# Two-norm block with attention scan and expert layer: second norm of chains 0 and 1 on ScalarE, late stages by halves of the tokens

**Profile.** One profiled execution on the slowest core, in us unless ns is written; L12 is line 12 of the kernel. 1 busy time (PEld: TensorE's weight loads), 2 busy tenths in 40 slices (PEclk: granted clock), 3 DMA queues, 4 the chain that ended last, 5 costly groups with the idle time before them and its releaser, 6 DMA issues. The chain is left out here.

```text
span 889.9 us, 12022 instructions
## 1 busy us (share of the span) xinstructions
PE 696.4 (78%) x3910; PEld 522.9 (59%) x3910; DVE 629.1 (71%) x875; ACT 269.2 (30%) x666; POOL 670.3 (75%) x500
## 2 busy tenths in 40 slices
PE   5769999888988888889875466756673699999981
PEld 3558766646646554555454344533332699989981
DVE  6657899999999999999999997897652740000033
ACT  3332322222222222222222122111111456656640
POOL 6897799998898898889886466468885617777761
PEclk9889999989999989999898787687886889999996
DMA  9910011110111011111101000011114237777774
GB/s 270 182 51 25 37 35 48 48 47 28 45 48 47 26 48 47 41 31 48 48 1 40 8 24 25 23 33 45 51 36 115 73 98 217 203 227 228 222 266 153
DMA packets 56515, 73.14 MB, mean 82 GB/s; under 512 B 7156, under 2 KB 32804, under 8 KB 56456
## 3 DMA queue, kind: packets, MB, share of 16 engines
q1 hardware_dynamic: 50728, 62.76, 25.7%
q0 software_dynamic: 4544, 9.38, 3.0%
q10 hardware_dynamic: 1184, 0.24, 0.1%
HBM read 34.72 MB, written 16.66 MB: 58 GB/s over the span
## 5 line engine op out<-in xcount | busy, mean ns | idle before, releaser
L1079 PE MATMUL ps_h<-terms,eye 128*128 128x512 f32 x480 | 255.7, 690 | 114.4 <-DVE terms L1471 114.4
L642 POOL TENSOR_TENSOR prod<-left,keys 128x768 f32<-128x768 f32 x160 | 288.3, 1827 | 18.3 <-DMA left<-ident_row 14.3
L1079 PEld LDWEIGHTS ps_h<-terms,eye 128*128 128x128 f32 x480 | 101.7, 222 | 241.6 <-issue 231.2
L651 POOL TENSOR_TENSOR q_sb<-left,z 128x512 f32<-128x512 f32 x78 | 97.2, 1268 | 79.3 <-DVE z L1447 79.2
L1411 DVE TENSOR_REDUCE score<-prod 128x48 f32<-128x1536 f32 x80 | 137.1, 1744 | 21.2 <-POOL prod L642 21.2
L1471 DVE TENSOR_TENSOR terms<-att,ps_v 128x1024 f32<-128x1024 f32 x120 | 138.9, 1212 | 0.4
L906 ACT ACTIVATE z_sq<-ps_h 128x512 f32<-128x512 f32 x80 | 47.8, 597 | 278.5 <-PE ps_h L1079 278.5
L703 POOL DMA_INDIRECT back_y<-prod,back_row x78 | 77.0, 988 | 41.6 <-ACT prod L989 23.1
L1617 DVE TENSOR_TENSOR v_sb<-v_sb,q_sb 128x1024 f32<-128x1024 f32 x4 | 4.9, 1222 | 136.6 <-DMA q_sb<-back_y 136.6
L1205 PE MATMUL ps_h<-rows_t,w_now 128*128 128x128 f32 x624 | 85.6, 282 | 4.4 <-DMA w_now<-in_L_ffn_w_dram 4.4
L1090 PEld LDWEIGHTS ps_v<-w_scan,both_t 128*128 128x128 f32 x640 | 78.4, 195 | 16.0 <-issue 14.1
(11 more groups left out here) (214 smaller groups left out, 928.7 us busy)
## 6 DMA issues: line engine op xcount, KB each, us to landing
w_now<-in_L_ffn_w_dram SPq DMA_DIRECT2D x78, 256.0 KB
left<-q_sb SPq DMA_DIRECT2D x36, 224.0 KB
prod<-sorted_h SPq DMA_DIRECT2D x18, 260.0 KB, 3.8
sorted_h<-terms SPq DMA_DIRECT2D x2, 1300.0 KB, 21.6
sorted_h<-terms SPq DMA_DIRECT2D x2, 1235.0 KB, 20.0
x_sb<-in_L_attn_x_dram SPq DMA_DIRECT2D x4, 512.0 KB, 6.7
v_sb<-back_y SPq DMA_DIRECT2D x4, 512.0 KB, 4.4
q_sb<-back_y SPq DMA_DIRECT2D x4, 512.0 KB, 5.3
```

Of the source, the lines that this page charges most:

```text
L642: tt(prod[:, n % 2, :, l], l4[:, :, l:l + 1, :].to_broadcast([P, J, KEYS, HD]), keys[:], ALU.mult).then_inc(pool_prod, 1)
L651: tt(q_sb[:, b, at], left[:, n % LEFTS, at], z[:, n % 2, at], ALU.add).then_inc(ready, 1)
L1079: last = nc.tensor.matmul(ps_h[:, half], eye[:], terms[:, half * J // 2:(half + 1) * J // 2, :, m], start=(m == 0), stop=(m == KEYS - 1))
```

**Timings so far.**

| what | value |
|---|---|
| time, median of 3 runs (range) | 889.78 us (888.16 to 890.82) |
| profiled execution: time, span | 891.69 us, 889.9 us |
| mean granted TensorE clock (share of full) | 0.888 |
| busy: PE, DVE, ACT, POOL | 696.4, 629.1, 269.2, 670.3 us |
| ScalarE, 128x512 squares from PSUM, mean of 80 | 597 ns |
| VectorE, sum of half a stage's products, mean of 80 | 1744 ns |

**Computes.**

```python
def _combine(left, right, W):
    q, k = left.reshape(B, T, LANES, hd), right.reshape(B, T, LANES, hd)
    v = ((left + right) @ W).reshape(B, T, LANES, hd)
    att = softmax(einsum('btld,btmd->btlm', q, k) * hd ** -0.5)
    z = einsum('btlm,btmd->btld', att, v)
    return left + (_rms_norm(z) / (1 + lane)).reshape(B, T, C)
# _pscan2: for d = 1, 2, 4, ... 512: x = _combine(x moved down by d tokens (identity above), x, W)
h = _layernorm(x) * (1 + ca) + sa
q = _pscan2(h @ W_up.T, polar_factor(W_scan_raw))
x = x + ga * ((q * (h @ W_v.T)) @ W_proj.T)
h = _layernorm(x) * (1 + cb) + sb            # the second norm
probs = softmax(h @ gate_w)                  # top 2 of 8, weights made to sum to 1
x = x + gb * sum_e(combine[e] * (gelu(h @ w1[e]) @ w2[e]))
```

**Modification.** For chains 0 and 1 the second norm goes another way. TensorE adds x to the projection in PSUM; ScalarE copies the sum to x in eight pieces of one token slot, with the sum over the channels accumulated; it squares the centred pieces likewise and makes the inverse root's first guess. VectorE keeps six small operations with intermediate values in PSUM, ScalarE scales and centres in eight more pieces, and GpSimd multiplies and adds the modulation rows. The choice of experts for these chains keeps its masks in PSUM. In the late stages GpSimd makes the products in two halves of four token slots, and VectorE sums each half when it is there; the second half of the copy has a semaphore of its own, and the DMA of the identity rows is issued first. Chains 2 and 3 keep their norm.

```diff
--- before.py
+++ after.py
...
+        wide_sum, wide_sq, wide_var, wide_refined = (
+            ps_y[:, 0, 4 * small + 2 * k * J:4 * small + 2 * (k + 1) * J].rearrange("p (b j) -> p b j", b=2)
+            for k in range(4))
+        at = 4 * small + 8 * J
+        wide_is_top = ps_y[:, 0, at:at + 2 * SLOTS * E].rearrange("p (r i e) -> p r i e", r=2, i=SLOTS)
+        wide_top = ps_y[:, 0, at + 2 * SLOTS * E:at + 2 * SLOTS * E + SLOTS]
...
                 put(at, "turn", "qv", b0)
                 put(at, "qv", b1)
                 put(at + 1, "apply", "proj", b0)
-                put(at + 1, "residual", b0)
-                put(at + 1, "variance_own", b0)
+                put(at + 1, "spread", b0)
                 put(at + 1, "turn", "qv", b1)
+                put(at + 1, "normalise", b0)
+                put(at + 2, "modulate_wide", b0)
                 put(at + 2, "apply", "proj", b1)
-                put(at + 2, "inverse_root", b0)
-                put(at + 2, "modulate", b0)
-                put(at + 2, "shift", b0)
-                put(at + 2, "residual", b1)
-                put(at + 2, "variance_own", b1)
+                put(at + 2, "spread", b1)
+                put(at + 2, "normalise", b1)
+                put(at + 3, "modulate_wide", b1)
                 put(at + 3, "turn", "h2", b0)
-                put(at + 3, "inverse_root", b1)
-                put(at + 3, "modulate", b1)
-                put(at + 3, "shift", b1)
                 put(at + 4, "apply", "gate", b0)
                 put(at + 4, "turn", "h2", b1)
                 put(at + 5, "apply", "gate", b1)
...
         def left_dmas(level):
-            shifted = len(rows_of(level))
-            return 2 + shifted if 1 << level < J else 2 * shifted + 1
+            return len(rows_of(level)) + (2 if 1 << level < J else 1)
         def left_count(n):
             return 16 * sum(left_dmas(order[m][1]) for m in range(n % LEFTS, n + 1, LEFTS))
+        def right_count(n):
+            return 16 * sum(len(rows_of(order[m][1])) for m in range(n % LEFTS, n + 1, LEFTS) if 1 << order[m][1] >= J)
         def chunk_blocks(q):
             return min(CHUNK, BLOCKS - q % CHUNKS * CHUNK)
...
                 else:
                     a = d // J
+                    if n >= LEFTS:
+                        sp.wait_ge(state_ready, n - LEFTS + 1)
+                    sp.dma_start(dst[0:a], ident[0:a]).then_inc(left_in[into], 16)
                     sp.wait_ge(half_ready, ready)
                     for lo, hi in rows_of(level):
                         sp.dma_start(dst[lo:hi, 0:mid], src[lo - a:hi - a, 0:mid]).then_inc(left_in[into], 16)
                     sp.wait_ge(state_ready, ready)
                     for lo, hi in rows_of(level):
-                        sp.dma_start(dst[lo:hi, mid:J], src[lo - a:hi - a, mid:J]).then_inc(left_in[into], 16)
-                    sp.dma_start(dst[0:a], ident[0:a]).then_inc(left_in[into], 16)
+                        sp.dma_start(dst[lo:hi, mid:J], src[lo - a:hi - a, mid:J]).then_inc(right_in[into], 16)
                 run_beside(n, moves)
             for n in range(STAGES, positions):
                 run_beside(n, moves)
...
                 tt(keys[:], q4[:, :, 1:LANES, :], q4[:, :, 0:1, :].to_broadcast([P, J, KEYS, HD]),
                    ALU.subtract).then_inc(keys_ready, 1)
+            def products_in_halves(n):
+                pool.wait_ge(left_in[n % LEFTS], left_count(n))
+                pool.wait_ge(keys_ready, n + 1)
+                if n >= 2:
+                    pool.wait_ge(summed, 2 * (n - 1))
+                l4 = left[:, n % LEFTS].rearrange("p j (l d) -> p j l d", l=LANES)
+                for at, lanes in ((slice(0, J // 2), range(LANES)), (slice(J // 2, J), range(LANES))):
+                    if at.start > 0 < right_count(n):
+                        pool.wait_ge(right_in[n % LEFTS], right_count(n))
+                    for l in lanes:
+                        last = tt(prod[:, n % 2, at, l], l4[:, at, l:l + 1, :].to_broadcast([P, J // 2, KEYS, HD]),
+                                  keys[:, at], ALU.mult)
+                        if l % 2:
+                            last.then_inc(pool_prod, 1)
             def products(n, lanes):
                 if lanes[0] == 0:
                     pool.wait_ge(left_in[n % LEFTS], left_count(n))
+                    if right_count(n) > 0:
+                        pool.wait_ge(right_in[n % LEFTS], right_count(n))
                     pool.wait_ge(keys_ready, n + 1)
                     if n >= 2:
...
                 pool.wait_ge(refined, 5)
                 tt(v_sb[:, b], v_sb[:, b], mod[:, b, CB:CB + 1, :].to_broadcast([P, J, C]),
                    ALU.mult).then_inc(scaled2_ready[b], 1)
+            def modulate_wide(b):
+                pool.wait_ge(normal_parts[b], J)
+                tt(v_sb[:, b], v_sb[:, b], mod[:, b, CB:CB + 1, :].to_broadcast([P, J, C]),
+                   ALU.mult).then_inc(wide_scaled[b], 1)
+                pool.wait_ge(wide_scaled[b], 1)
+                tt(h2[:, b * J:(b + 1) * J, 0:C], v_sb[:, b], mod[:, b, SB:SB + 1, :].to_broadcast([P, J, C]),
+                   ALU.add).then_inc(h2_ready[b], 1)
             def centre_early(b):
...
                 if n + 1 < STAGES:
                     if waits_for_neighbour(n + 1):
                         differences(n + 1)
-                        products(n + 1, range(LANES))
+                        products_in_halves(n + 1)
                     else:
                         products(n + 1, range(2, LANES))
                 if n + 2 < STAGES and not waits_for_neighbour(n + 2):
                     differences(n + 2)
-                run_beside(n, {"scatter": scatter, "back": back, "shift": shift, "qv": qv,
+                run_beside(n, {"scatter": scatter, "back": back, "shift": shift, "qv": qv, "modulate_wide": modulate_wide,
                                "inverse_power": inverse_power, "modulate_pool": modulate_pool})
         @block.scalar
...
             def apply_out(what, b):
                 act.wait_ge(t_full, t_use["apply", what, b] + 2)
                 if what == "proj":
-                    nc.scalar.activation(v_sb[:, b].rearrange("p j c -> p (j c)"), ps_t[:], ACT.Copy).then_inc(t_free, 2)
+                    for j in range(J):
+                        nc.scalar.activation(x_sb[:, b, j], ps_t[:, j * C:(j + 1) * C], ACT.Copy,
+                                             accum_out=stat[:, b, 0, j:j + 1]).then_inc(spread_parts[b], 1)
+                    act.wait_ge(spread_parts[b], J)
+                    nc.scalar.activation(stat[:, b, 3], stat[:, b, 0], ACT.Copy, scale=-1.0 / C).then_inc(t_free, 2)
                 else:
                     at = slice(b % 2 * J, (b % 2 + 1) * J)
                     nc.scalar.activation(logit[:, 0, at].rearrange("p j e -> p (j e)"), ps_t[:, 0:J * E],
                                          ACT.Copy).then_inc(t_free, 2)
+            def spread(b):
+                act.wait_ge(t_free, t_use["apply", "proj", b] + 2)
+                for j in range(J):
+                    nc.scalar.activation(q_sb[:, b, j], x_sb[:, b, j], ACT.Square, bias=stat[:, b, 3, j:j + 1],
+                                         accum_out=stat[:, b, 4, j:j + 1]).then_inc(spread_parts[b], 1)
+                act.wait_ge(spread_parts[b], 2 * J)
+                nc.scalar.activation(stat[:, b, 1], stat[:, b, 4], ACT.Copy, scale=1.0 / C,
+                                     bias=1e-5).then_inc(spread_parts[b], 1)
+                act.wait_ge(spread_parts[b], 2 * J + 1)
+                nc.scalar.activation(stat[:, b, 2], stat[:, b, 1], ACT.Ln).then_inc(spread_parts[b], 1)
+                act.wait_ge(spread_parts[b], 2 * J + 2)
+                nc.scalar.activation(stat[:, b, 5], stat[:, b, 2], ACT.Exp, scale=-0.5).then_inc(spread_parts[b], 1)
+                act.wait_ge(spread_parts[b], 2 * J + 3)
+                nc.scalar.activation(stat[:, b, 1], stat[:, b, 5], ACT.Square, scale=0.5 ** 0.5).then_inc(spread_parts[b], 1)
+            def normalise(b):
+                act.wait_ge(wide_root_ready[b], 2)
+                for j in range(J):
+                    nc.scalar.activation(v_sb[:, b, j], x_sb[:, b, j], ACT.Identity, scale=stat[:, b, 7, j:j + 1],
+                                         bias=stat[:, b, 6, j:j + 1]).then_inc(normal_parts[b], 1)
             def proj(b):
                 transposed_out(("qv", b))
...
             does = {"proj_out": proj_out, "proj": proj, "squares": lambda b: squares(B + b), "gate": gate_out,
                     "inverse_root": lambda b: inverse_root(B + b), "second_exp": exponential, "count": count,
                     "step": expert_step}
-            ahead = {"apply": apply_out, "inverse_root": does["inverse_root"], "second_exp": exponential}
+            ahead = {"apply": apply_out, "spread": spread, "second_exp": exponential}
             behind = {"turn": turn_out, "count": count}
             both_out(0)
```

(91 more changed lines are left out.)

**Effect.** Change in run time: -3.1%.

The changed kernel took 863.0 us (median of 4 runs, 858.86 to 865.6), the kernel before, timed beside it, 890.3 us (888.16 to 891.15). The ratio is 0.9693, 95% interval 0.9649 to 0.9736: 27.3 us, 3.1%, less.

What follows compares the result with a forecast made beforehand. Stage 31 was taken as bound by VectorE, whose norm work stood before the second score sum. Savings of 3 + 9.5 + 4.5 + 5 + 4.5 = 26.5 us led to 863.5 us, range 856 to 873.

Steps and rivals of the forecast that it cites:

- Stage 31 would give 9.5 us: Stage 31: the second score sum came 12.4 us after the products ended; less 3 us for ScalarE's pieces, 9.5 us gained.
- The price on ScalarE: Stage 31: the last eight ScalarE pieces, estimated at 0.25 to 0.45 us each, stand before the next root, costing 3 us.
- Stages 30 and 32 would give 3 and 4.5 us: Stages 30 and 32: VectorE loses 7.1 and 9.1 us of norm work, giving about 3 and 4.5 us beyond the slack.
- slack of 3.9 us: Stage 31 before the change: 16.3 us of VectorE norm work less the 12.4 us delay of the second score sum.
- GpSimd's second row operation: Changed norm on GpSimd: its second row operation should fit in the pause after the products; no time was assigned.
- Stage 34 would give 5 us: Stage 34: the choice held the second sum 5.1 us past the products; masks in PSUM should save 5 us.
- Products by halves of the token slots: Late stages not bound by VectorE: halved products with early identity rows save most of a wait, some 4.5 us together.
- The row that it rests on: Profile row of a late stage: a 1.23 us wait, mostly saved, less about 0.5 us for twice the operations.
- The way to end slower: Stages 30 and 31: accumulating ScalarE pieces above 1.2 us hold squares and roots over 20 us, about 895 us; chance of slower 0.03.

**Why the prediction was right, and where terms of its sum were mis-sized.**

The prediction was 863.5 us and the time 863.0 us. The main cause is the one it named: VectorE's norm of chains 0 and 1 stood ahead of the score sums of stages 30 to 32 and held the scan. With this norm moved to ScalarE and nothing else changed the kernel took 871.7 us instead of 889.8, 18.1 us less, and these three stages shortened by 2.5, 8.9 and 3.8 us.

That the two times lie half a microsecond apart is luck. The forecast summed 26.5 us over the stages; stages 29 to 39 together gave 24.6, and some 3 us of the difference between the profiled executions lie behind the last z, where no run ties them to the change. Within the sum four terms came out too large, one too small, and a gain of 1.4 us (stage 35) and a loss of 0.7 us (stage 29) were not in it.

- **Stage 31 would give 9.5 us: 12.4 us by which the second score sum came behind the products, less 3 us for ScalarE.** It gave 8.9. The price on ScalarE was right: eight scaling pieces took 3.17 us ahead of the next root, and z waited 3.21 us for it. The other pieces came 0.25 us (copies from PSUM) and 0.39 us (squares) apart; they fitted before TensorE's result in this stage.
- **Stages 30 and 32 would give 3 and 4.5 us, from VectorE's work less a slack of 3.9 us.** They gave 2.5 and 3.8. In stage 30 ScalarE gets the projection late, and VectorE waited 4.9 us for the sums of squares.
- **GpSimd's second row operation fits in its pause.** It did: after both, GpSimd still waited 3.3 us for z in stage 31 and 0.9 us in stage 32.
- **Stage 34 would give 5 us, since with the masks in PSUM the choice of experts would no longer hold the second score sum.** It gave 6.3, but with the masks alone moved it gave 3.3 us, and this sum was not the last thing that z waited for: in the kernel before, VectorE was done with it 2.81 us before the root came. The root waits on ScalarE behind transposes on TensorE, and TensorE waited for the choice. From the start of the stage the choice was made after 16.3 us before, 14.2 us with the masks alone and 12.8 us with the whole change; from there to the next z it took 8.0, 6.8 and 5.2 us. So 3.5 of the 6.3 us come from the earlier choice and 2.8 us from what follows it. The operations that still read two SBUF operands took 0.68 to 1.46 us beside product instructions of full length, and 0.37 to 0.84 us beside those of half length.

  TensorE idled 4.8 us for the choice before, 3.5 us with products by halves alone, 2.7 us with the masks alone, and the second four transposes behind that took 2.08 us each time, at a granted clock of 0.50 (1.2 GHz); with the whole change it idled 1.3 us, and they took 1.16 us at 1.00 (2.4 GHz).
- **Products by halves of the token slots, with the identity rows copied early, would give 4.5 us by an earlier start in the late stages that VectorE does not bind.** This step was mis-sized. The row that it rests on gives 1.23 less 0.5, some 0.7 us a stage, so 4.5 us is six such stages. Stages 33 and 36 to 39 together gave 2.5 us, nearly all in stages 37 and 38 (1.5 and 1.0). There GpSimd sets the pace: state, keys, products and scatters follow each other with gaps of about 0.3 us or less in the changed kernel, its waits of 1.8 and 1.7 us for the copy are gone, and its products take 0.6 us longer. Stage 33 gave nothing although its products began without a wait for the copy and ended 12.2 instead of 12.7 us behind the start of the state's update: z waits there for the root, and the root's first guess waits on ScalarE behind the transposes that TensorE makes after its sums. The trace of the changed kernel, stage 33:

```profile
524.73 7.88 PE L1150 MATMUL ps_h<-terms,eye 128*128 128x512 f32 x12 [2.56 <-DVE terms L1557]
...
526.04 7.67 POOL L659 TENSOR_TENSOR prod<-left,keys 128x384 f32<-128x384 f32 x8
...
534.65 1.74 DVE L1497 TENSOR_REDUCE score<-prod 128x48 f32<-128x1536 f32 x1
...
536.22 0.60 ACT L882 ACTIVATE both_t<-ps_t 128x512 f32<-128x512 f32 x1 [0.79 <-PE ps_t L1136]
...
536.71 0.19 ACT L939 ACTIVATE ln_arg<-ps_y 128x32 f32<-128x32 f32 x1
...
537.46 0.20 DVE L1524 SCALAR_TENSOR_TENSOR ps_y<-newton,ps_y 128x32 f32<-128x32 f32 x1 [1.07 <-ACT newton L944]
```

  The second sum ends at 536.39, but the root's operations (ACT L939 onward) start only when the second copy of the transposes (ACT L882) is out, and VectorE idles 1.07 us for them. The stage's length follows TensorE's twelve matmuls that sum the terms (PE L1150): they took 7.88 us here, 7.81 before, 7.43 with the halves alone and 7.08 with the old norm kept and its small values put in PSUM, and the stage took 17.68, 17.60, 17.22 and 16.88 us.
- **What the prediction left out: the length of a GpSimd instruction sets how much longer VectorE's operations on two SBUF operands take beside it.** With the products by halves alone the kernel took 879.9 us, 9.9 us less; 6.1 us lie in stages 30 to 32, where the old norm set the pace and its small operations took 0.92 us instead of 1.7. With the norm on ScalarE that part has nothing left to win, so the parts do not add: norm, halves and choice alone gave 18.1, 9.9 and 3.4 us, 31.4 together, and all at once 27.3. Stage 35, where small operations place the experts' rows and no gain was forecast, gave 1.4 us; with the halves alone it gave 0.9, with the norm alone 0.1. A part of the old norm's cost was these slow operations: with the norm kept on VectorE and only its small values put in PSUM the kernel took 881.5 us instead of 889.8, and the small operations fell from 1.7 to 0.17 us.
- **The way to end slower, pieces above 1.2 us on ScalarE, did not occur**: the pieces came 0.25 to 0.4 us apart, with a separate read of the accumulator of about 0.2 us that overlaps the next piece.

Stage 29, which the prediction did not name, is 0.7 us longer with the norm on ScalarE (14.34 us with this part alone, 13.67 before). There TensorE's twelve matmuls that sum the terms took 8.3 us instead of 6.9, at a granted clock of 0.76 instead of 0.88 over the stage, and the squares of z came later. Open: why the clock was lower there, as with the norm alone TensorE had idled 2.6 us ahead of these matmuls, like before.

**What to carry to other kernels.**

Look for the engine whose work beside the main chain lies, in program order, ahead of the operation that the chain waits for, and credit only what lies beyond that stage's slack; then look who ends the wait next (here ScalarE's pieces, 3.2 us). Where VectorE and GpSimd work side by side, keep one operand of a VectorE operation in PSUM (small operations fell from 1.7 to 0.17 us) or make GpSimd's instructions shorter (from 1.7 to 0.92 us), and look at which operations then come to lie beside GpSimd's: they lengthened in turn. Gains of parts need not add: once the norm had left VectorE, the halves gave nothing in stages 30 to 32, while in stage 34 masks and halves alone gave 3.3 and 1.5 us and the whole change 6.3. Before a producer is started earlier, read what its stage's last wait is: in stage 33 an earlier start was worth nothing.

**What the runs showed of the hardware.**

A VectorE operation of eight columns took 1.55 to 1.74 us with both operands in SBUF beside GpSimd products of 1.8 us, mostly 0.91 to 0.95 us beside products of half the size, and 0.16 to 0.17 us with one operand in PSUM. GpSimd pays too: eight half products took 9.6 us beside such operations and the large ones behind them, and 7.7 us without them.

The Trainium skill, page "SBUF — State Buffer", section "Who interferes with whom", says that a VectorE instruction with two SBUF inputs contends with a GpSimd instruction that reads SBUF, since its second input comes through a read interface that the two share. The same page of the Trainium skill, section "SBUF: two separate sides", says that whichever of the two starts first holds the shared ports for its whole instruction while the other blocks. These runs agree: the added time follows the length of the GpSimd instruction (1.7 against 0.92 us) and vanishes with one operand in PSUM. The section "Who interferes with whom" of that page of the Trainium skill also says that a VectorE instruction with at most one SBUF input, outside its two-port modes, does not contend; the 0.17 us operations of the changed norm agree.

One SBUF operand alone was not always enough. In stage 35 of the changed kernel, beside products of half the size, a scalar operation of 16 columns from SBUF to SBUF took 0.94 us and a copy of eight columns 0.78 us; the same two took 0.19 and 0.17 us in the tail, with no products beside them.
